# A pre-norm attention and top-1 MoE block: token rows sent to their experts from inside the combination, expert tiles unrolled, results scattered to the output

## The chip, the core and the metric

The kernel runs on one core of a Trainium2 chip. The metric is device time in microseconds of one execution. The core has five engines with queues of their own: TensorE (PE), VectorE (DVE), ScalarE (ACT), GpSimd (POOL) and SyncE (SP, here only a queue of transfers). They meet through semaphores. A tile is 128 rows.

## What is computed

The input is q, 2 x 2048 rows of 256, in fp32. Cut to what matters:

```python
x = x + attn(layernorm(x))      # 16 heads of 16, relative-position table clipped at +-128
x = x + moe(layernorm(x))

def moe(x):                      # 8 experts, 256 -> 1024 -> 256
    probs = softmax(x @ wr + br)
    top_p, top_i = top_k(probs, 2)
    gate = top_p[:, 0] / (top_p[:, 0] + top_p[:, 1])
    for e in range(8):
        hout = gelu(x @ w1[e] + b1[e]) @ w2[e] + b2[e]
        out += where(top_i[:, 0] == e, hout * gate, 0)
```

Each row goes through one expert only, the one with the largest logit; the second largest sets its gate.

## The kernel before

The program is a row of blocks with a barrier of all engines between: `project` (layer norm, q, k, v), `attend` (32 pairs of batch and head), `combine`, `route`, `experts`, `gather`. N = 4096 rows make NT = 32 tiles; ST = 16 is the number of tiles of one batch.

`attend` works through DRAM for the relative term: rows a_stage go out to `band_rows` and come back skewed as a_band (L446 stores, L457 loads, both on SP). At its start POOL issues zeros: to the two ends of the bands (L555), and five transfers to `x_slots` (L558), since slots that no row takes must hold something; then it makes the identity matrix (L90).

`combine` (L831) has ST iterations of B = 2 tiles, one of each batch. SP loads x (L870) and the turned context ct (L873); POOL adds the output bias to x (L902, xb); PE multiplies ct with Wo into po (L942); DVE adds po and xb to x1 (L971), takes statistics (L974, L978), a reciprocal (L990) and the normal rows xn (L994); PE turns them (L950, pn) and makes logits (L958, pl), which DVE stores with their bias (L986). SP stores x1 and xn to DRAM (L878 on). In every iteration ACT splits half of an expert's weights into an fp16 high part (L923, times 64) and DVE into a low part (L982): 16 halves, 8 experts, each raw half 1 MB loaded on the ACT queue.

`route` takes the logits of all rows: the maximum and the second, one-hot rows, ranks by matmul with a triangle of ones, a start for each expert rounded up to whole tiles, a slot for each row. Then SP loads the normal rows back and POOL scatters them, 128 rows an instruction, into `x_slots` (L1046). `owner` names the expert of each of 39 tiles.

`experts` (L1121) runs 20 pairs of tiles, the first and last apart and 18 in a loop (L1155) on every engine. PE: the two owners as register loads (L1230), up layer of both tiles (L1215, 48 matmuls of 128 columns each: high by high, low by high, high by low), turns of the next pair (L1204), down layer of both (L1226, 24 matmuls of 256 columns each). ACT makes gelu (L1266) and the high part of x (L1255), DVE the halves of gelu (L1288, L1290), the low part of x (L1279) and the result (L1297). SP loads slots (L1168) and stores results (L1172).

`gather` (L1305): POOL gathers each row's result by its slot (L1323), DVE multiplies it with the gate and adds x1 (L1332), SP stores the output (L1340).

Each engine's order is the order in which the code was written; there is no scheduler.

Of the kernel before, what the change touches and what calls it, by code (L numbers as in the profile page):

```python
# [15 lines left out]
P = 128  # L16
# [45 lines left out]
SLOTS = (SLOT_TILES + 1) * P  # L62
# [259 lines left out]
def scratch(nc):  # L322

    def dram(name, shape, dt):
# [12 lines left out]
        "x1": dram("x_attended", [N, E], fp32),  # L337
        "xn": dram("x_normal", [N, E], fp32),
        "xs": dram("x_slots", [SLOTS, E], fp32),
        "y": dram("y_slots", [SLOTS, E], fp32),  # L340
# [3 lines left out]
def attend(nc, hbm, v_all):  # L344

    with ExitStack() as ctx:
# [31 lines left out]
        ident_done, const_done, rel_in, zeros_done, zeros_stored, slots_zero = (  # L378
            sem(f"a_{n}") for n in ("ident_done", "const_done", "rel_in", "zeros_done", "zeros_stored", "slots_zero"))
# [30 lines left out]
        with nc.Block() as block:  # L410

            @block.sync
            def _(sp):
# [94 lines left out]
                for n in range(BH):  # L508
# [41 lines left out]
            def _(pool):  # L550
# [6 lines left out]
                for t in range(0, SLOTS, 8 * P):  # L557
                    pool.dma_start(hbm["xs"][t:t + 8 * P].rearrange("(p t) e -> p (t e)", p=P), zeros[:]).then_inc(slots_zero, 16)  # L558
# [54 lines left out]
                pool.wait_ge(slots_zero, 16 * (SLOTS // (8 * P)))  # L613
# [214 lines left out]
WS = 64.0  # L828


def combine(nc, io, hbm, w1, w2, logits):  # L831


    with ExitStack() as ctx:
# [3 lines left out]
        wo, wr = sb("c_wo", [P, 2, E]), sb("c_wr", [P, 2, NE])  # L838
        bo, br, eps = sb("c_bo", [P, E]), sb("c_br", [P, NE]), sb("c_eps", [P, 1])
        raw = [sb(f"c_raw{i}", [P, 2 * FI]) for i in range(2)]  # L840

        x, ct = sb("c_x", [P, 2, B, E]), sb("c_ct", [P, 2, B, 2, P])
        xb, x1, xn = sb("c_xb", [P, 2, B, E]), sb("c_x1", [P, 2, B, E]), sb("c_xn", [P, 2, B, E])
        stats, mv, sd, rs = sb("c_stats", [P, B, 6]), sb("c_mv", [P, B, 2]), sb("c_sd", [P, B]), sb("c_rs", [P, B])
        xnt = sb("c_xnt", [P, 2, B, 2, P])
        ps = lambda n, s: ctx.enter_context(nc.psum_tensor(n, s, fp32))
# [3 lines left out]
        ident_done, consts_in, eps_done = sem("c_ident_done"), sem("c_consts_in"), sem("c_eps_done")  # L850
        raw_in, hi_done, lo_done = [sem(f"c_raw_in{i}") for i in range(2)], sem("c_hi_done"), sem("c_lo_done")
        x_in, ct_in, stored = ([sem(f"c_{n}{k}") for k in range(2)] for n in ("x_in", "ct_in", "stored"))
        xb_done, o_done, x1_done, stats_done, mv_done, sd_done, rs_done, xn_done, turned, xnt_done, lp_done, l_done, tick = (
            sem(f"c_{n}") for n in ("xb", "o", "x1", "stats", "mv", "sd", "rs", "xn", "turned", "xnt", "lp", "l", "tick"))

        x_h = io["L0_attn_q"].rearrange("b (t p) e -> p t b e", p=P)
        rows = lambda name: hbm[name].rearrange("(b t p) e -> p t b e", p=P, b=B)
        ct_h = hbm["ct"].rearrange("b (m p) s -> p b m s", p=P)

        with nc.Block() as block:  # L860

            @block.sync
            def _(sp):
                sp.dma_start(wo[:], io["L0_attn_Wo"].rearrange("(c p) n -> p c n", p=P)).then_inc(consts_in, 16)
                sp.dma_start(bo[:], io["L0_attn_bo"].rearrange("(a n) -> a n", a=1).to_broadcast([P, E])).then_inc(consts_in, 16)

                def load(i):
                    k = i % 2
                    sem_wait(sp, xb_done, i - 1)
                    sp.dma_start(x[:, k], x_h[:, i]).then_inc(x_in[k], 16)  # L870
                    sem_wait(sp, o_done, i - 1)
                    for b in range(B):
                        sp.dma_start(ct[:, k, b], ct_h[:, b, :, i * P:(i + 1) * P]).then_inc(ct_in[k], 16)  # L873
# [12 lines left out]
                for i in range(ST):  # L886
                    if i + 2 < ST:
                        load(i + 2)
                    store(i)
# [487 lines left out]
```

## Time and profile before

| | us |
|---|---|
| median of 3 runs | 2235.93 (2235.86 to 2238.06) |
| profiled execution | 2236.37, its span 2234.5 |
| project | 0 to about 131 |
| attend | 133.8 to 1656.0 |
| combine | 1656.0 to 1808.4 |
| route | 1808.4 to 1869.3 |
| experts | 1869.3 to 2180.7 |
| gather | 2180.7 to 2234.5 |

Over the span PE is busy for 86%, DVE 71%, ACT 66%, POOL 55%. These shares are made by attention, two thirds of the time; in the last 578 us they differ from stage to stage, so the stages are read apart. The page's 40 slices show it: PE falls from 9 tenths to 5 and 2 in the slices of the combination and the route, returns to 9 with the experts and is 0 in the last slice, while the granted clock (PEclk) goes from 9 to 7, 6, 6, 5 and back to 9.

### The profile page before, as it was taken

What the parts mean: (1) busy time and instruction counts of PE and PEld (TensorE: products, weight loads), DVE (VectorE), ACT (ScalarE), POOL (GpSimd) and SP (SyncE); (2) the same over time, 40 slices, a digit from 0 to 9 for tenths busy, and PEclk for the clock granted to TensorE, in tenths of its full rate; (3) what the DMA queues carried; (4) which work ended last, traced back from release to release, by engine and by line L of the source; (5) the groups of instructions that cost most, each with busy time, mean ns of one, the idle gap of its engine ahead of it and who ended that gap; (6) DMA issues with size and microseconds to landing.
All of it is one profiled execution on the core that took longest, in us unless ns stands there. A gap on an engine that the chain in (4) does not pass through costs nothing. (4 is left out here: it accounts for less than half of the span.)

```text
span 2234.5 us, 42825 instructions
## 1 busy us (share of the span) xinstructions
PE 1930.8 (86%) x14195; PEld 841.2 (38%) x14196; DVE 1589.8 (71%) x2795; ACT 1481.1 (66%) x3059; POOL 1235.5 (55%) x1586
## 2 busy tenths in 40 slices
PE   6868999999999999999999999999955623999990
PEld 3521333333333333333333333333324423777770
DVE  3468899999999999999999999999106631333332
ACT  2212898999899989998999899989833311333330
POOL 3256677777777777777777777777202333000005
PEclk9965999999999999999999999999976656999995
DMA  4476676677667766777677667775427842111107
GB/s 111 150 213 222 159 197 190 186 199 189 196 187 195 196 193 187 193 197 194 187 190 194 198 186 189 198 196 174 125 81 232 255 159 81 34 32 38 38 26 228
DMA packets 341854, 368.41 MB, mean 165 GB/s; under 512 B 35168, under 2 KB 314160, under 8 KB 340912
## 3 DMA queue, kind: packets, MB, share of 16 engines
q1 hardware_dynamic: 326112, 331.56, 53.2%
q0 software_dynamic: 5072, 17.88, 2.5%
q10 hardware_dynamic: 10496, 16.78, 2.4%
q8 instruction: 94, 1.54, 0.3%
q14 instruction: 80, 0.66, 0.1%
HBM read 203.82 MB, written 153.92 MB: 160 GB/s over the span
## 5 line engine op out<-in xcount | busy, mean ns | idle before, releaser
L776 DVE TENSOR_REDUCE a_top<-a_m 128x1 f32<-128x512 f32 x2048 | 1272.7, 681 | 114.7 <-PE a_m L637 103.7
L761 ACT ACTIVATE a_p<-a_sc 128x512 f32<-128x512 f32 x2048 | 1109.8, 605 | 135.1 <-PE a_sc L658 54.7
L637 PE MATMUL a_m<-a_mk,a_mq 48*128 48x512 f16 x2048 | 724.9, 394 | 18.6 <-DVE a_top L776 18.5
L676 PE MATMUL a_o<-a_p,a_v 128*32 128x512 f32 x4096 | 546.5, 606 | 0.7 <-ACT a_p L761 0.7
L658 PE MATMUL a_sc<-a_ql,a_kk 51*128 51x512 f16 (+3 forms) x1280 | 414.1, 350 | 0.8 <-ACT a_p L761 0.5
L564 POOL TENSOR_SCALAR a_over<-a_diff 128x512 f32<-128x512 f32 (+2 forms) x384 | 365.0, 950 | 33.6
L658 PE MATMUL a_sc<-a_qr,a_kk 51*128 51x512 f16 (+3 forms) x1152 | 337.5, 346 | 0.2
L747 ACT ACTIVATE a_stage<-a_r 128x384 f32<-128x384 f32 x512 | 251.5, 491 | 81.0 <-PE a_r L630 64.7
L666 PE MATMUL a_sc<-a_ident,a_band 128*128 128x128 f32 x1472 | 273.7, 293 | 0.0
L637 PEld LDWEIGHTS a_m<-a_mk,a_mq 48*128 48x128 f16 x2048 | 191.6, 94 | 143.9 <-DVE a_top L776 87.3
L658 PEld LDWEIGHTS a_sc<-a_ql,a_kk 51*128 51x128 f16 x1280 | 116.9, 93 | 296.2 <-ACT a_p L761 232.7
L666 PEld LDWEIGHTS a_sc<-a_ident,a_band 128*128 128x128 f32 x1472 | 152.0, 141 | 186.3 <-issue 186.3
L1266 ACT ACTIVATE e_g<-e_ph,e_b 128x128 f32<-128x128 f32 x320 | 91.0, 369 | 189.2 <-PE e_ph L1215 189.2
L1323 POOL DMA_INDIRECT g_y<-y_slots,slot x32 | 33.5, 1046 | 321.2 <-PEq L1318 311.8
L630 PE MATMUL a_r<-a_rel,a_mq 48*128 48x384 f16 x512 | 171.6, 335 | 25.2 <-POOL a_ident L90 14.9
L658 PEld LDWEIGHTS a_sc<-a_qr,a_kk 51*128 51x128 f16 x1152 | 93.1, 94 | 265.0 <-ACT a_p L761 219.1
L566 POOL TENSOR_TENSOR a_fold<-a_over,a_stage 128x512 f32<-128x512 f32 x128 | 162.6, 1270 | 10.7
L562 POOL TENSOR_TENSOR a_diff<-a_stage 128x512 f32<-128x512 f32 x128 | 163.1, 1274 | 0.1
L562 POOL TENSOR_TENSOR a_diff<-a_fold 128x256 f32<-128x256 f32 (+1 forms) x256 | 151.2, 590 | 20.1
L1288 DVE CAST e_gh<-e_g 128x1024 f16<-128x1024 f32 x40 | 27.8, 694 | 152.3 <-ACT e_g L1266 152.3
L587 POOL TENSOR_TENSOR a_acc<-a_stage 128x4 f32<-128x4 f32 x128 | 26.3, 206 | 197.9 <-issue 172.2
L676 PEld LDWEIGHTS a_o<-a_p,a_v 128*32 128x32 f32 x4096 | 80.8, 108 | 116.8 <-issue 115.8
(163 smaller groups left out, 1997.6 us busy)
## 6 DMA issues: line engine op xcount, KB each, us to landing
band_rows<-a_stage SPq DMA_DIRECT2D x128, 764.0 KB, 4.7
a_band<-band_rows SPq DMA_DIRECT2D x128, 512.0 KB, 4.6
a_band<-band_rows SPq DMA_DIRECT2D x128, 256.0 KB, 5.6
c_raw<-in_L_ffn_w ACTq DMA_DIRECT2D x16, 1024.0 KB, 9.2
a_mq<-q_stack SPq DMA_DIRECT2D x64, 192.0 KB, 5.3
a_kk<-k_stack SPq DMA_DIRECT2D x64, 192.0 KB, 3.9
a_v<-v_all SPq DMA_DIRECT2D x32, 256.0 KB, 4.5
a_mk<-k_stack SPq DMA_DIRECT2D x64, 96.0 KB, 5.4
```

What stands on the lines that cost most here:

```text
L562: pool.tensor_tensor(diff[:, :, 0:w], a, b, ALU.subtract).then_inc(tree, 1)
L564: pool.tensor_scalar(over[:, :, 0:w], diff[:, :, 0:w], 0.0, None, ALU.max).then_inc(tree, 1)
L566: pool.tensor_tensor(to, over[:, :, 0:w], b, ALU.add).then_inc(tree, 1)
L630: pe.matmul(rb[:, 0:RW], mq[at, k, t * P:(t + 1) * P], rel[at], start=True, stop=True).then_inc(rel_out, 1)
L637: pe.matmul(ring[(4 * T + x) % 3][:], mq[at, k, t * P:(t + 1) * P], mk[at, k, c0:c0 + 4 * P], start=True, stop=True).then_inc(to_take, 1)
L658: mm = pe.matmul(to[:, (i0 - lo) * P:(i1 - lo) * P], kk[at, k, j * P:(j + 1) * P], q[at, k, c0:c0 + (i1 - i0) * P], start=i0 == lo, stop=T ...
L666: mm = pe.matmul(sc[(4 * (ST * n + j) + x) % 3][:, (i - 4 * bank) * P:(i - 4 * bank + 1) * P], band[:, i, c0:c0 + P], ident[:], start=Fals ...
L676: mm = pe.matmul(o[VC * g:VC * g + VC, :], v[:, k, j], pb[:, s % 2, 4 * P * g:4 * P * (g + 1)], start=j == 0, stop=True, skip_group_check= ...
L747: act.activation(stage[:, y % 2, t], rb[:, 0:RW], ACT.Copy).then_inc(evac, 1)
L761: act.activation(pb[:, s % 2, 4 * P * bank:4 * P * (bank + 1)], sc[u % 3][:], ACT.Exp, scale=SOFT).then_inc(exps, 1)
L776: dve.tensor_reduce(top[:, k, t, quarter_:quarter_ + 1], ring[(4 * T + x) % 3][:], AX.X, ALU.max).then_inc(taken, 1)
L1266: act.activation(g[:, k, n], ph[k][:, n], ACT.Gelu, bias=b1[:, ds(e[k] * IC + n, 1)], scale=1.0 / WS)\
```

## The change

**Start of attention.** The five transfers of zeros to `x_slots` (L558) go. POOL's queue there, before and then after (a_zeros is the tile of zeros, a_ident the identity):

```order
L551 MEMSET a_zeros 128x2048
L555 DMA band_rows<-a_zeros 128x16x128 [waits a_zeros_done]
L555 DMA band_rows<-a_zeros 128x16x128 x3
L558 DMA x_slots<-a_zeros 128x2048 x5
L88 MEMSET a_ident 128x128
L90 AFFINE_SELECT a_ident<-a_ident 128x128 [waits a_ident_done]
```

```order
L549 MEMSET a_zeros 128x2048
L553 DMA band_rows<-a_zeros 128x16x128 [waits a_zeros_done]
L553 DMA band_rows<-a_zeros 128x16x128 x3
L87 MEMSET a_ident 128x128
L89 AFFINE_SELECT a_ident<-a_ident 128x128 [waits a_ident_done]
```

The identity now stands right behind the bands' zeros.

**End of attention.** At head BH-2 of 32, SP issues `load_first`: Wo, bo, wr, br, b1 and the first four tiles of x, for the next block.

**Combination and route are one block.** Rows go out while the combination runs. A row of 260 floats holds x1, its mean, its reciprocal deviation, the gap between the best two logits and its number. Every expert has a region of N + 128 rows in DRAM (`x_rows`), so a row's place is known as soon as its rank among the rows so far is: `free` counts on. Two iterations (four tiles) form a group r: DVE `choose(r)` (9 small instructions, in iteration 2r+4), PE `rank(r)` (14 matmuls with bf16 ones) and DVE `place(r)` (5 small instructions, both in iteration 2r+5), POOL `send(r)` (4 indirect scatters). The rows stand in a ring of GR = 3 groups, and the first write into a group (`attended`, L1080, every even iteration) waits until the group three before has been sent. `normal(i-1)` stands behind `attended(i)` on DVE. Weights of 4 experts are split here, a half in every second iteration. Then SP fills the tail of each expert's last tile with zero rows whose number is N, beside the last sends.

DVE in the combination, before: one iteration and the head of the next (c_mv the statistics, w1h and w1l the high and low weights, c_pl the logits in PSUM).

```order
L978 BN_AGGR c_mv<-c_stats 128x2 [waits c_sd,c_stats]
L978 BN_AGGR c_mv<-c_stats 128x2
L982 SCALAR_TENSOR_TENSOR w1l<-c_raw,w1h 128x2048 [waits c_hi_done]
L986 TENSOR_TENSOR logits<-c_pl,c_br 128x2x8 [waits c_lp]
L990 RECIPROCAL c_rs<-c_sd 128x2 [waits c_sd]
L994 TENSOR_SCALAR c_xn<-c_x,c_mv,c_rs 128x256 [waits c_turned,c_rs]
L994 TENSOR_SCALAR c_xn<-c_x,c_mv,c_rs 128x256
L971 TENSOR_TENSOR c_x<-c_po,c_xb 128x512 [waits c_stored1,c_xb,c_o]
```

And after, from the statistics of iteration 5 to the head of iteration 6 (c_row is the ring of rows, c_pr the ranks, c_free the counters, c_slot the places, c_sent0 a landed send).

```order
L1086 BN_AGGR c_row<-c_stats 128x2
L1091 RECIPROCAL c_row<-c_sd 128x2 [waits c_sd]
L1095 TENSOR_SCALAR c_xn<-c_row 128x256 [waits c_turned,c_rs]
L1095 TENSOR_SCALAR c_xn<-c_row 128x256
L1100 TENSOR_TENSOR c_logits<-c_pl,first_br 128x16 [waits c_lp]
L1118 TENSOR_TENSOR c_at<-c_pr,c_free 128x32 [waits c_ranked]
L1119 TENSOR_TENSOR c_at<-c_at,c_oh 128x32 [waits c_step]
L1120 TENSOR_TENSOR c_free<-c_pr,c_free 128x8 [waits c_step]
L1121 TENSOR_REDUCE c_slotf<-c_at 128x4 [waits c_step]
L1122 CAST c_slot<-c_slotf 128x4 [waits c_step]
L1127 SCALAR_TENSOR_TENSOR w1l<-raw,w1h 128x2048 [waits hi_done]
L1080 TENSOR_TENSOR c_row<-c_po,x_tiles 128x2x256 [waits c_sent0,c_xb,c_o]
```

The normalising and the weights' split have changed places, the placing has come between, and the next x1 has a wait for a send.

**Experts.** 39 tiles are written out on every engine in place of the loop. SP loads rows of a tile into a ring of 8; POOL normalises them (x minus mean, times reciprocal deviation) and scatters each tile's results by the rows' numbers straight to the output, where a number of N or more is left out. The gate is 0.5 (1 + tanh(gap / 2)), tanh on ACT. The other four experts' weights are split at tiles 0, 2, 4 and 5. `gather` and its slots go.

PE's tile loop before, the end of a pair and the head of the next (e_ph the up layer's result, e_py the down layer's, w2l low weights, owner the table of experts):

```order
L1226 MATMUL e_py<-w2l,e_gh 128x256
L1155 UNCONDITIONAL_BRANCH
L1155 ISA
L1230 TENSOR_LOAD owner
L1230 ISA x3
L1230 TENSOR_LOAD owner
L1230 ISA x2
L69 ISA [waits e_xl_done]
L1215 ISA [waits e_g_done]
```

After, the end of a tile's up layer, the turns of the tile two on, and the head of the down layer of the tile before; then the end of that and the next tile's up layer:

```order
L1276 REGISTER_ALU
L1276 MATMUL e_ph<-e_xh,w1l 128x128
L1264 MATMUL e_px<-e_ident,x_tiles 128x128 [waits e_xl_done,e_xs_done]
L1264 MATMUL e_px<-e_ident,x_tiles 128x128
L1288 REGISTER_ALU [waits e_gl_done]
L1288 MATMUL e_py<-w2h,e_gh 128x256
```

```order
L1288 MATMUL e_py<-w2l,e_gh 128x256
L1296 TENSOR_LOAD owner
L1296 ISA x2
L1276 ISA [waits e_g_done,lo_done,e_xl_done]
L1276 MATMUL e_ph<-e_xh,w1h 128x128
L1276 REGISTER_ALU
```

One owner is loaded per tile, between a down layer and an up layer, and the branch is gone.

The diff, cut to these places:

```diff
@@ attend
-                for t in range(0, SLOTS, 8 * P):
-                    pool.dma_start(hbm["xs"][t:t + 8 * P].rearrange("(p t) e -> p (t e)", p=P), zeros[:]).then_inc(slots_zero, 16)
...
+                    if n == BH - 2:
+                        load_next(sp)
@@ combine, POOL
+                def send(r):
+                    k = r % GR
+                    pool.wait_ge(slot_done, r + 1)
+                    pool.wait_ge(gap_done, r + 1)
+                    pool.wait_ge(named, r + 1)
+                    for q in range(4):
+                        pool.indirect_dma_start(out=hbm["xs"], out_offset=bass.IndirectOffsetOnAxis(ap=slot[:, k, q:q + 1], axis=0),
+                                                in_=row[:, k, q], in_offset=None, bounds_check=SPARE - 1, oob_is_err=True).then_inc(sent[k], 16)
+                for r in range(GROUPS + 2):
+                    for i in (2 * r + 2, 2 * r + 3):
+                        if i < ST:
+                            bias(i)
+                    if r < GROUPS:
+                        name(r)
+                    if r >= 2:
+                        send(r - 2)
@@ combine, DVE
+                    if i % 2 == 0:
+                        sem_wait(dve, sent[i // 2 % GR], 64 * (i // 2 // GR))
+                    dve.tensor_tensor(to[:, :, 0:E], po[k][:], x[:, i % XR], ALU.add).then_inc(x1_done, 1)
...
+                for i in range(ST + 2):
+                    if i < ST:
+                        attended(i)
+                    if 1 <= i <= ST:
+                        normal(i - 1)
+                    if i >= 3:
+                        scored(i - 3)
+                    if i >= 4 and i % 2 == 0:
+                        choose(i // 2 - 2)
+                    if i >= 5 and i % 2 == 1:
+                        place((i - 5) // 2)
+                    if i < ST and i % 2 == 1:
+                        low(i)
@@ experts, SP
+                    if t >= RING - 2 and EARLY + t - RING + 3 < NE:
+                        load_weights(EARLY + t - RING + 3)
+                    first = sp.value_load(first_row[0:1, t:t + 1], min_val=0, max_val=SPARE)
+                    sem_wait(sp, stored[k], 16 * (t // RING))
+                    sp.dma_start(row[:, k], hbm["xs"][ds(first, P)]).then_inc(row_in[k], 16)
@@ experts, PE
-                    e = [pe.value_load(owner[0:1, ds(2 * i + k, 1)], min_val=0, max_val=NE - 1) for k in range(2)]
...
+                for t in range(T + 1):
+                    if t < T:
+                        e = pe.value_load(owner[0:1, t:t + 1], min_val=0, max_val=NE - 1)
+                        first[t] = up(t, e)
+                    if t + 2 < T:
+                        turn(t + 2)
+                    if t >= 1:
+                        down(t - 1, first.pop(t - 1))
```

## Rows read from the trace of the kernel before

**Rows 1.** Stages: window, us, busy of PE, PEld, DVE, ACT, POOL, clock, DMA, GB/s

```profile
133.80:1656.00 1522.20, 1469.42 (x10592) 475.71 (x10592) 1324.58 (x2244) 1300.51 (x2593) 1088.41 (x1452) 0.97 0.68 187
1656.00:1808.40 152.40, 85.97 (x320) 69.18 (x320) 82.14 (x161) 43.31 (x49) 37.48 (x34) 0.62 0.72 223
...
1869.30:2180.70 311.40, 275.62 (x2961) 236.19 (x2961) 105.28 (x160) 103.61 (x362) 0.46 (x2) 0.98 0.12 38
```

**Rows 2.** Timeline, attention's start: start, us, engine, instructions [idle before <-releaser]

```profile
140.58 2.67 POOL L558 DMA_DIRECT2D x_slots<-a_zeros  x5
174.07 0.49 ACT L747 ACTIVATE a_stage<-a_r 128x384 f32<-128x384 f32 x1 [12.92 <-DMA band_rows<-a_stage]
175.26 15.04 DVE L776 TENSOR_REDUCE a_top<-a_m 128x1 f32<-128x512 f32 x25 [9.04 <-PE a_m L637]
```

**Rows 3.** DMA view, window 134 to 180 us

```profile
DMA packets 4744, 13.63 MB, mean 296 GB/s; under 512 B 463, under 2 KB 2277, under 8 KB 4101
```

**Rows 4.** Timeline, start of the combination

```profile
1670.28 6.69 PE L942 MATMUL c_po<-c_wo,c_ct 128*128 128x256 f32 x16 [26.32 <-DMA c_br<-in_L_ffn_br]
1674.12 0.69 DVE L971 TENSOR_TENSOR c_x<-c_po,c_xb 128x512 f32<-128x512 f32 x1 [17.97 <-PE c_po L942]
```

**Rows 5.** The tile c_ct: its loads, from issue to landing

```profile
DMA to landing us min/median/max: 2.2/6.0/9.9
```

**Rows 6.** Timeline, iterations of the combination

```profile
1714.59 1.41 POOL L902 TENSOR_TENSOR c_xb<-c_x,c_bo 128x256 f32<-128x256 f32 x2 [8.93 <-DMA c_x<-in_L_attn_q]
1757.02 1.97 PE L942 MATMUL c_po<-c_wo,c_ct 128*128 128x256 f32 x8
1784.15 2.77 POOL L902 TENSOR_TENSOR c_xb<-c_x,c_bo 128x256 f32<-128x256 f32 x1
1787.31 0.68 DVE L971 TENSOR_TENSOR c_x<-c_po,c_xb 128x512 f32<-128x512 f32 x1
1787.45 1.11 PE L950 MATMUL c_pn<-c_ident,c_xn 128*128 128x128 f32 x4 [4.28 <-DVE c_xn L994]
1788.91 0.25 DVE L978 BATCH_NORM_AGGREGATE c_mv<-c_stats 128x2 f32<-128x6 f32 x2
1789.92 3.76 PE L942 MATMUL c_po<-c_wo,c_ct 128*128 128x256 f32 x8
1793.00 2.29 DVE L982 SCALAR_TENSOR_TENSOR w1l<-c_raw,w1h 128x2048 f16<-128x2048 f32 x1 [3.84 <-ACT w1h L923]
1795.48 0.73 DVE L994 TENSOR_SCALAR c_xn<-c_x,c_mv,c_rs 128x256 f32<-128x256 f32 x2
1796.13 0.68 DVE L971 TENSOR_TENSOR c_x<-c_po,c_xb 128x512 f32<-128x512 f32 x1
```

**Rows 7.** Timeline of the route: a small DVE operation and the scatters

```profile
1816.17 0.17 DVE L1101 TENSOR_TENSOR r_room<-r_cnt,r_rem 128x8 f32<-128x8 f32 x1
1863.74 0.97 POOL L1046 DMA_INDIRECT x_slots<-r_xn,slot  x1 [0.30 <-issue]
```

**Rows 8.** The tile x_slots, POOL: last scatters, from issue to landing

```profile
DMA to landing us min/median/max: 2.4/2.4/2.4
```

**Rows 9.** Timeline, start of the experts

```profile
1877.82 0.39 PE L1215 MATMUL e_ph<-e_xh,w1h 128*128 128x128 f16 x2 [0.73 <-DVE e_xl L1279]
```

**Rows 10.** Timeline of PE, one pair of the tile loop, and the loop's end

```profile
1998.42 0.33 PE L1215 MATMUL e_ph<-e_xh,w1h 128*128 128x128 f16 x2 [1.04 <-issue]
2006.17 0.65 PE L1204 MATMUL e_px<-e_ident,e_xs 128*128 128x128 f32 x4
2013.44 0.33 PE L1215 MATMUL e_ph<-e_xh,w1h 128*128 128x128 f16 x2 [1.03 <-issue]
...
2177.17 0.27 PE L1226 MATMUL e_py<-w2l,e_gh 128*128 x1
```

**Rows 11.** The owner's register loads on PE's queue: count, ns min/median/max, when

```profile
L1230 PEldq TENSOR_LOAD <-owner x40: 299/301/492, 1876.0 to 2162.5; - x40
```

**Rows 12.** Timeline of the gather: POOL beside DVE's two-input operations

```profile
2207.23 1.28 POOL L1323 DMA_INDIRECT g_y<-y_slots,slot  x1 [0.30 <-issue]
```

More of the change, by code:

```diff
@@ L882, in _ @@
                 load(0)
                 load(1)
[L884 to L891 removed]
+                sp.wait_ge(fill_done, 2)
@@ L1123, in experts @@
+                then(dve.tensor_scalar(rowf[:], rowf[:], float(SPARE), None, ALU.min))
+                dve.tensor_copy(first_row[:], rowf[:]).then_inc(tables, 1)
+                dve.wait_ge(tables, 2)
+def experts(nc, io, hbm, out, w1, w2, raw, raw_in, hi_done, lo_done, b1, owner, first_row, xs, ys):
     with ExitStack() as ctx:
@@ L1227, in down @@
                     mm.then_inc(y_done, 1)
-                def tiles(i, more):
-                    e = [pe.value_load(owner[0:1, ds(2 * i + k, 1)], min_val=0, max_val=NE - 1) for k in range(2)]
-                    first = [pe.snap(e[k] * (2 * 2 * FI)) for k in range(2)]
-                    for k in range(2):
-                        up(i, k, first[k])
-                    for k in range(2) if more else ():
-                        turn(i + 1, k)
-                    for k in range(2):
-                        down(i, k, first[k])
@@ L1240, in _ @@
-                for k in range(2):
-                    turn(0, k)
-                tile_pairs(pe, tiles)
+                for t in range(2):
+                    turn(t)
+                first = {}
+                for t in range(T + 1):
+                    if t < T:
[3 more added lines that the diff above has]
+                        turn(t + 2)
+                    if t >= 1:
+                        down(t - 1, first.pop(t - 1))
@@ new lines, in _ @@
+                act.activation(warm[:], b1[:, 0:1], ACT.Gelu)
+                for t in range(2):
+                    high(t)
+                for t in range(T):
+                    if t in split_at:
+                        high_weights(split_at[t])
+                    middle(t)
+                    act.wait_ge(row_in[t % RING], 16 * (t // RING + 1))
+                    sem_wait(act, gate_done, t - 3)
+                    act.activation(bend[:, t % 4:t % 4 + 1], row[:, t % RING, GAP:GAP + 1], ACT.Tanh, scale=0.5).then_inc(bend_done, 1)
+                    if t + 2 < T:
+                        high(t + 2)
@@ L1344, in build @@
+                for t in range(2):
+                    low(t)
+                for t in range(T + 1):
+                    if t in split_at:
+                        low_weights(split_at[t])
+                    if t < T:
+                        split(t)
+                    if t + 2 < T:
+                        low(t + 2)
+                    if t >= 1:
+                        finish(t - 1)
 def build(nc, io, out):
```

634 lines of the change are left out of this document (313 added, 321 removed).

## The prediction

> **What bounds the kernel now.** I read the table of stages first, then the timelines of the places that the change touches. In [rows 1] (PE, PEld, DVE, ACT and POOL busy, granted clock, DMA share, GB/s for each stage) attention takes 1522.2 of the 2234.5 us and PE is busy for 1469 of them; the change touches only its first 40 us and its last loads. The rest takes 578 us. In the combination PE is busy 86.0 of 152.4 us at a clock of 0.62: a chain, not an engine, sets it. Routing, 60.9 us between them, is a stage of small steps and scatters without matrix work. The experts are the one dense stage: PE 275.6 of 311.4 us at 0.98. The final gather has no PE work: 57.1 us lie between the last matmul [rows 10] and the end. So the change can save what no engine needs: the route, the gather, the starts of stages, the gaps of the tile loop. It pays in the combination, which takes over the scatters.
>
> **The change part by part.** Everything is counted against the profiled execution, 2236.4 us with a span of 2234.5; the median is 0.4 us lower, so nothing is corrected for.
>
> *Start of attention.* POOL loses five 1 MB transfers of zeros [rows 2], which make 5.24 of the 13.63 MB moved in the first 46 us [rows 3]. Beside them the first band store is late: ACT waits 12.92 us for it and DVE then 9.04 us [rows 2]. At 296 GB/s the 8.4 MB that stay need 28 us and not 46, so the waits can vanish; attention repeats one rhythm after that and keeps the shift. Bounds: 1.7 us (of POOL's 2.67 us of issues, what delayed PE's identity) to 12.9. I take DVE's: **−9**. The nine loads that SP gets two heads before the end stand behind the last band work of its queue; what follows there is the context's way out of the last heads, some 20 us later, which hides them, hence 0.
>
> *Start of the combination.* Before, PE starts when the last constant lands, and x1 of the first tile is reached 18.1 us into the stage [rows 4]. After, constants and x lie in SBUF, so only the two ct loads stand ahead: a landing of 2.2 to 9.9 us [rows 5] (4.4 taken with both issues, below the median of 6.0, since the weights' raw loads now wait for ct), and 3.84 us from PE's start to x1 [rows 4]. That is 8.2: **−10** (−4 to −11).
>
> *Iterations.* From x1 of tile 0 to x1 of tile 15 took 122.0 us [rows 4, 6], 8.14 each. After, DVE normalises tile i−1 only behind the statistics of tile i, so an iteration is a ring: x1, statistics and aggregates 1.85 us (1787.31 to 1789.16), normalising 0.92 (a reciprocal, then 0.73), and then PE's 6.23 us (1787.45 to 1793.68) before the next x1 [rows 6]. At this stretch's clock that is about 9.0; where PE runs warm, its projection alone is 1.8 shorter (1.97 and not 3.76 [rows 6]). I take 8.8 for an even iteration: PE idles part of each, as now. In odd iterations from i=5 DVE also places four tiles (five small operations of 0.17 [rows 7], 0.21 each with the wait between), and from i=6 on each even iteration's first DVE instruction waits until the scatters of the group three back, released by that very placing, have landed. Behind that wait stand x1, statistics and all that PE gets next. Only the split of a weight half (2.29 us [rows 6]) lies between. Up to the placing's end 1.85+0.95+0.25+1.05 = 4.1; four scatters at 0.97+0.30 [rows 7], stretched a little beside DVE, 4.1; landing 2.4 to 3 [rows 8]: about 11.4 (10.8 to 13). The first interval has no normalising (3.3), the second starts cold (7.5), three run at 8.4, then five odd at 11.4 and five even at 8.8: 3.3+7.5+25.1+57+44 = 136.9, **+15** (0 to +28). Four of eight experts' weights move out of this stage, and the stores of x1 and of the normal rows go; both were beside the chain.
>
> *After the last tile.* x1 of tile 15 to the experts' start: 73.1 us [rows 6, 9]. After: the last iteration 6.6, normalising 0.9, PE's transposes, logits and rank matmuls 4.5, then scoring, choosing and placing, 15 small DVE operations with waits, some 6: placing ends at +18. Behind it four scatters 5.1 and a landing of 2.4, or beside them eight tail fills on SP, some 0.9 each, and 2 for landing: 28, and 1.5 for the barrier. 29.5: **−43.6** (−36 to −47).
>
> *Start of the experts.* First matmul 8.55 us after the block's start [rows 9]; after, no load and turning of b1, but a register load, a row load, POOL's normalising and two turns: 6.1: **−2.4** (0 to −4).
>
> *Tile loop.* Before, a pair takes 15.02 us from first matmul to first matmul [rows 10]: two up layers 7.75, turns and two down layers 6.24, and 1.03 in which PE waits for its own sequencer (loop branch, two owner loads). 40 tiles: 299.6 us from 1877.82 to 2177.4 [rows 9, 10]. After, 39 unrolled tiles: up(t), turn(t+2), down(t−1). Half of 7.75+6.24 is 7.0. The loop branch is gone; one owner load of 0.30 [rows 11] stands ahead of each up layer, and the sequencer can run ahead of the last matmuls of a down layer, so I take 0 for it between 0 and 0.5. The waits: up(t) needs xl(t), ready one down layer and one up layer earlier; down(t−1) needs the halves of gelu(t−1), for which a turn, a down and an up layer (some 7 us) now lie between, where before it was an up layer or a down layer and the turns. ACT (103.6 us over 40 tiles [rows 1], 2.6 each, and a tanh), DVE (2.6 each by the same row, and two more operations) and POOL (one normalising, one scatter) stay far below 7. The four late weight splits (two halves of 2.3 us on DVE [rows 6], somewhat less on ACT) sit at tiles 0, 2, 4, 5, in those engines' slack; if that cover fails, POOL's normalising of tile 7 and 8 waits behind SP's weight loads and PE behind it. 39×7.0 = 273, and 2.5 for a cold start and one such bubble: 275.5: **−24** (−32 to −4).
>
> *End.* From the last matmul to the end 57.1 us [rows 10]. After: two DVE operations 1.1, a scatter 0.3, landing 2.4: 3.8: **−53.3** (−55 to −51).
>
> Sum −9−10+15−43.6−2.4−24−53.3 = −127.3: **2109 us**.
>
> **A rule weighed.** A scatter issued in the gather beside two-input DVE work took 1.28 us [rows 12] where one alone took 0.97 [rows 7]; a bias addition on POOL took 2.77 beside a weight split and 0.70 without [rows 6]. So POOL loses time, some 0.3 to 2.1 us an instruction, beside DVE. The Trainium skill (SBUF — State Buffer, section "SBUF: two separate sides") goes further: a transfer issued by GpSimd stays without descriptors until VectorE's instruction lets go of the shared port pair, about 3.1 us in place of 0.62. That rule speaks against moving scatters beside DVE; the 1.28 row does not bear it out, the 2.77 row resembles it.
>
> The owner load is 0.30 us here. The Trainium skill (DMA: Bandwidth & Descriptors, section "Latency and other measured facts") gives `tensor_load` a floor of 600 ns; were it exposed at that, the loop would have 12 us more than with the row's figure.
>
> **The rivals.** (A) The scatters are covered: POOL issues them at 0.97 and they land before DVE asks, iterations stay at 8.1 and the loop keeps 6.8 a tile. For it: 2.4 us of landing. Against: releaser and waiter stand one weight split apart in the order. 2109−15−8 = **2086**. (B) POOL is stretched as in the 2.77 row: two of each four scatters lie beside the split or the placing and lose 2.07: 4.1 in five groups, and 4 at the tail: 2109+25 = **2134**. (C) The loop doesn't do what it says: owner load or the down layer's wait takes 0.5 per tile, the rate stays at 7.51: 39×0.5 = +20, **2129**. For it: 1.03 us of sequencer idle per pair. (D) The wait at attention's start stays, bound by the band itself: +9, **2118**. (E) Slower than before: a wait in every tile lets the chip grant TensorE the lower clock, as in the combination, where eight matmuls of the projection take 3.76 us and warm ones 1.97 [rows 6]. A tile would cost 7.0×1.9 = 13.4, 6.4 more; over 39 tiles +250, **2359**. It decides against the change if more than half of the tiles (127 of 250) run so. Against it: 0.98 in this stage with about 1 us idle in 15 [rows 1, 10].
>
> **How the numbers follow.** Forecast (all terms as taken) 0.45; A 0.18; B 0.14; C 0.13; D 0.06; E 0.02; the rest, 0.02, is a mishap that eats the gain. The range takes A's and B's times with the bounds of the terms: 2080 to 2142; what is left out is E, and sums in which two rivals meet. 0.2% (4.5 us) is about what a measurement of this kernel can tell from no change; all cases but E and the rest lie far on the faster side: faster 0.97, same 0.01, slower 0.02.
>
> **What would show it.** Right: DVE's reduce in the first 45 us idles below 2 us; first x1 8 us into the combination; every second x1 from tile 6 on preceded by DVE idle of 2 to 4 us whose releaser is a scatter; x1 to x1 alternating about 9 and 11; 30 us from the last x1 to the experts; 7.0 us a tile at a clock near 1; some 4 us behind the last matmul. Wrong: no idle ahead of the even x1 (A), scatters of 2 us and more (B), a tile at 7.5 with idle ahead of each up layer (C), the clock below 0.9 in the experts (E). The largest single risks are the iteration ring and the tail, whose small operations I only count.

## The result and the profile after

The changed kernel takes 2110.36 us (median of 4 runs, 2108.92 to 2111.42); the kernel before took 2236.99 us beside it (2235.86 to 2238.24). The ratio is 0.9433, with a 95% interval of 0.9417 to 0.945. The profiled span fell from 2234.5 to 2108.8 us.

The table of stages of the changed kernel, with the columns of [rows 1]: attention, combination with route, and experts (to the last work on DVE).

```profile
133.70:1648.70 1515.00, 1470.12 (x10592) 475.38 (x10592) 1324.98 (x2244) 1300.00 (x2594) 1087.94 (x1448) 0.97 0.68 185
1648.70:1827.10 178.40, 96.68 (x433) 79.77 (x433) 83.28 (x283) 30.28 (x43) 66.20 (x84) 0.61 0.42 131
1827.10:2103.60 276.50, 266.61 (x2886) 231.08 (x2886) 144.80 (x242) 119.09 (x400) 100.03 (x79) 0.97 0.20 63
```

Combination and route took 152.4 + 60.9 us before and take 178.4 now, at a granted clock of 0.61 (0.62 and 0.50 before). PE's matmul time in the experts is nearly what it was (266.6 against 275.6 for one tile more), and the stage is 35 us shorter. Cut at the same marks as the prediction's sum, the two traces give:

| term | forecast | before | after | difference |
|---|---|---|---|---|
| start of attention (start of the combination) | −9 | 1656.0 | 1648.7 | −7.3 |
| block's start to first x1 | −10 | 18.1 | 6.4 | −11.7 |
| x1 of tile 0 to x1 of tile 15 | +15 | 122.0 | 145.1 | +23.1 |
| x1 of tile 15 to the experts' block | −43.6 | 73.14 | 26.95 | −46.2 |
| experts' block to first up layer | −2.4 | 8.55 | 6.4 | −2.1 |
| tile loop | −24 | 299.63 | 268.86 | −30.8 |
| last matmul to the end | −53.3 | 57.1 | 6.4 | −50.7 |
| sum | −127.3 | | | −125.7 |

The sum is right to 2 us, but two terms are off by 8 and 7 us in opposite directions. The experiments are mostly about those two.

**Start of attention** (timeline; start, us, engine, instruction, idle before and what ended it), beside [rows 2]:

```profile
135.83 4.67 POOL L553 DMA_DIRECT2D band_rows<-a_zeros  x4 [0.30 <-POOL a_zeros L549]
...
165.64 0.49 ACT L742 ACTIVATE a_stage<-a_r 128x384 f32<-128x384 f32 x1 [6.50 <-DMA band_rows<-a_stage]
...
166.83 28.79 DVE L771 TENSOR_REDUCE a_top<-a_m 128x1 f32<-128x512 f32 x48 [2.62 <-PE a_m L632]
```

The wait for the first band store is halved, not gone: ACT waits 6.50 us where it waited 12.92, and DVE 2.62 where it waited 9.04. DVE resumes at 166.83 in place of 175.26, 8.4 us earlier: 6.4 by the shorter wait, and 2.0 because its first reduce starts at 142.62 in place of 144.61, with the identity made earlier.

**Start of the combination** (timeline), beside [rows 4]: PE now waits for ct, for 1.72 us, and x1 follows 6.4 us after the block's start at 1648.69.

```profile
1651.48 5.21 PE L1038 MATMUL c_po<-first_wo,c_ct 128*128 128x256 f32 x16 [1.72 <-DMA c_ct<-ctx_turned]
...
1655.06 0.69 DVE L1080 TENSOR_TENSOR c_row<-c_po,x_tiles 128x512 f32<-128x512 f32 x1 [6.24 <-PE c_po L1038]
```

**One odd and one even iteration** (timeline), beside [rows 6]:

```profile
1693.24 0.17 DVE L1122 CAST c_slot<-c_slotf 128x4 uint32<-128x4 f32 x1
1693.32 2.28 DVE L1127 SCALAR_TENSOR_TENSOR w1l<-raw,w1h 128x2048 f16<-128x2048 f32 x1
...
1694.34 2.28 POOL L965 DMA_INDIRECT x_rows<-c_row,c_slot  x1 [8.01 <-DVE c_slot L1122]
...
1699.51 0.98 POOL L965 DMA_INDIRECT x_rows<-c_row,c_slot  x1 [0.30 <-issue]
...
1703.26 0.69 DVE L1080 TENSOR_TENSOR c_row<-c_po,x_tiles 128x512 f32<-128x512 f32 x1 [7.67 <-DMA x_rows<-c_row,c_slot]
...
1712.18 0.69 DVE L1080 TENSOR_TENSOR c_row<-c_po,x_tiles 128x512 f32<-128x512 f32 x1 [4.38 <-PE c_po L1038]
```

Follow one group. Its places are written at 1693.41. The first scatter starts 0.93 us later and ends at 1696.62, 1.02 us after the weights' split on DVE has ended (1695.60); the other three take 1.0 each. The last one is issued at 1699.51, and x1 of the even iteration starts 3.75 us after that, having waited 7.67 us with the scatters named as releaser. The same stands ahead of all five even iterations from tile 6 on (6.39 to 7.78 us). From x1 to x1 it is 13.5 us (1689.79 to 1703.26) and then 8.9, by turns.

**Tail** (timeline): eight fills on SP lie beside the last scatters, and the experts' block begins at 1827.11.

```profile
1816.02 9.03 SPq L922 DMA_DIRECT2D x_rows<-c_fill  x8
1820.84 0.98 POOL L965 DMA_INDIRECT x_rows<-c_row,c_slot  x1 [0.31 <-issue]
1827.11 0.20 POOL L87 MEMSET e_ident<- 128x128 f32 x1 [5.29 <-POOLq L900]
```

**Tile loop and end** (timeline of PE, POOL's last scatter, and the DRAIN that ends POOL's queue, from the view of line L1207: count, ns min/median/max, when), beside [rows 10]:

```profile
1833.53 0.39 PE L1276 MATMUL e_ph<-e_xh,w1h 128*128 128x128 f16 x2 [0.37 <-issue]
...
2065.15 0.30 PE L1276 MATMUL e_ph<-e_xh,w1h 128*128 128x128 f16 x2
...
2069.08 0.41 PE L1264 MATMUL e_px<-e_ident,x_tiles 128*128 128x128 f32 x2
2069.33 0.27 PE L1288 MATMUL e_py<-w2h,e_gh 128*128 x1
...
2071.96 0.33 PE L1276 MATMUL e_ph<-e_xh,w1h 128*128 128x128 f16 x2
...
2102.12 0.27 PE L1288 MATMUL e_py<-w2l,e_gh 128*128 x1
...
2104.34 0.97 POOL L1244 DMA_INDIRECT out<-first_wo,e_row  x1 [1.94 <-DVE first_wo L1374]
...
L1207 POOLq DRAIN  x1: 4431/4431/4431, 2104.1 to 2104.1; - x1
```

A tile takes 6.81 us here (2065.15 to 2071.96): up layer 3.93, turns 0.25, down layer 2.63, and no idle in brackets. The last scatter has landed at 2106.42; POOL's DRAIN ends at 2108.54, and the kernel 0.2 us later.

### The profile page after: what moved, and what is told of

Same layout as the page of the kernel before. It is cut to its first block and busy times, and to the rows that moved or that the text cites. A ratio compares the mean times of both kernels' runs of the same rounds, so it can differ in the third digit from the quotient of the medians.

```text
span 2108.8 us, 42654 instructions
## 1 busy us (share of the span) xinstructions
PE 1930.0 (92%) x14231; PEld 843.9 (40%) x14231; DVE 1607.7 (76%) x2929; ACT 1481.7 (70%) x3088; POOL 1297.2 (62%) x1639
## 5 line engine op out<-in xcount | busy, mean ns | idle before, releaser
L625 PE MATMUL a_r<-a_rel,a_mq 48*128 48x384 f16 x512 | 171.4, 335 | 16.3 <-POOL a_ident L89 12.4
L1322 ACT ACTIVATE e_g<-e_ph,b 128x128 f32<-128x128 f32 x312 | 88.9, 371 | 138.6 <-PE e_ph L1276 138.3
L558 POOL TENSOR_TENSOR a_diff<-a_fold 128x256 f32<-128x256 f32 (+1 forms) x256 | 151.6, 592 | 20.1
L558 POOL TENSOR_TENSOR a_diff<-a_stage 128x512 f32<-128x512 f32 x128 | 163.0, 1273 | 0.2
L1244 POOL DMA_INDIRECT out<-first_wo,e_row x39 | 44.3, 1137 | 150.6 <-DVE first_wo L1374 149.2
```

Of the source, the lines that this page charges most:

```text
L558: pool.tensor_tensor(diff[:, :, 0:w], a, b, ALU.subtract).then_inc(tree, 1)
L625: pe.matmul(rb[:, 0:RW], mq[at, k, t * P:(t + 1) * P], rel[at], start=True, stop=True).then_inc(rel_out, 1)
```

## Experiments on the combination

**A row ring of four groups.** One number changes.

```diff
-XR, GR = 4, 3
+XR, GR = 4, 4
```

> The changed kernel with a row ring of four groups in place of three, nothing else. Theory (the even iterations wait for scatters to land): the five waits of 6.4 to 7.8 us before x1 lose what lies beyond the normal rhythm, 13.5 goes to about 8.9 from x1 to x1 five times, so the combination is some 22 us shorter and the time about 2088 us. Rival (the scatters slow the stage itself, by POOL's or the transfers' load, and the wait is only where that shows): x1 to x1 stays above 11 us in these iterations and the time above 2098 us.

Measured 2088.53 us (2086.98 to 2094.76), 0.9351 of the kernel before (0.9331 to 0.9372). Two x1 in the timeline, of which the first had waited 7.67 us for scatters in the changed kernel:

```profile
1700.46 0.69 DVE L1080 TENSOR_TENSOR c_row<-c_po,x_tiles 128x512 f32<-128x512 f32 x1 [3.10 <-PE c_po L1038]
1710.22 0.69 DVE L1080 TENSOR_TENSOR c_row<-c_po,x_tiles 128x512 f32<-128x512 f32 x1 [3.97 <-PE c_po L1038]
```

No x1 waits for a scatter any more; from the first x1 to the last it is 121.5 us, as before the change. The scatters are as long as they were (2.25 to 2.29 us for the first of the groups placed beside a split, 1.0 for the others), so the wait alone cost the 23 us.

**The weights' split out of the scatters' way.**

```diff
-                    if i < ST and i % 2 == 1:
+                    if i < ST and i % 2 == 0:
                         low(i)
```

> The changed kernel with the low half of the weights' split moved from odd to even iterations on DVE, behind choosing, so that no split runs beside the first scatter of a group; ring of three as it is. Theory (the first scatter of each group takes 2.28 us because DVE's two-input split of 2.28 us keeps POOL out until it ends): all scatters take about 1.0 us, the even x1 follow 1.3 us earlier five times, about 2104 us. Rival (the first scatter after a pause is long by itself): it stays at 2.3 us and the time at 2110 us.

Measured 2109.76 us (2107.17 to 2112.87). Scatter and x1 of the first sent group, and the first two x1:

```profile
1656.20 0.69 DVE L1080 TENSOR_TENSOR c_row<-c_po,x_tiles 128x512 f32<-128x512 f32 x1 [6.50 <-PE c_po L1038]
1662.34 0.68 DVE L1080 TENSOR_TENSOR c_row<-c_po,x_tiles 128x512 f32<-128x512 f32 x1
...
1721.23 1.00 POOL L965 DMA_INDIRECT x_rows<-c_row,c_slot  x1 [11.28 <-DVE c_slot L1122]
...
1729.12 0.69 DVE L1080 TENSOR_TENSOR c_row<-c_po,x_tiles 128x512 f32<-128x512 f32 x1 [8.70 <-DMA x_rows<-c_row,c_slot]
```

The mechanism is the theory's: the first scatter of a group takes 1.0 us (1.14 the first time), and the long intervals are 12.0 to 12.3 us where they were 13.1 to 13.6 (the last one 10.9 against 12.2). The time is the rival's, and the trace says why: in tile 0 the split now stands ahead of the second x1 and waits 2.16 us for ACT's high half, so that x1 to x1 there takes 6.1 us and not 1.7. Of the 6.3 us that five groups give, the first iteration takes back 4.5; the expectation had left that out.

The Trainium skill (SBUF — State Buffer, section "SBUF: two separate sides") holds that a transfer issued by GpSimd gets no descriptors until VectorE's instruction lets go of the shared port pair. The two traces agree with that for a two-input operation on DVE: 2.28 us, ending 1.0 us behind the split, against 1.0 without one. The price here was 1.3 us a group.

**Constants loaded late.** The nine loads move from the end of attention to the start of the block.

```diff
+                load_first(sp, io, first, first_in, x, x_in)
                 load(0)
...
-            attend(nc, hbm, v_all, lambda sp: load_first(sp, io, first, first_in, x, x_in))
+            attend(nc, hbm, v_all, lambda sp: None)
```

> The changed kernel with its nine early loads (constants and four tiles of x) issued at the start of the combination, ahead of the ct loads, in place of the end of attention. Theory (the first x1 waits for what is loaded last): the first x1 goes from 6.4 us after the block's start to 15 to 18, 2119 to 2122 us. Rival (ct sets the start anyway): within 3 us, up to 2113 us.

Measured 2118.8 us (2115.52 to 2118.88). The first x1, in a block that begins at 1650.07:

```profile
1663.36 0.69 DVE L1081 TENSOR_TENSOR c_row<-c_po,x_tiles 128x512 f32<-128x512 f32 x1 [13.16 <-PE c_po L1039]
```

It comes after 13.3 us, 6.9 later than in the changed kernel and not quite the 15 to 18 that was expected; the time is 8.4 us longer. The rival's time falls. What PE waits for last is still ct, but ct is issued at 1654.74, behind the nine loads and 4.7 us into the block, where it was issued with the block's start, and then takes 2.0 us longer to come.

**The projection one tile ahead.** With the ring of four, PE projects tile i+1 before it turns tile i−1.

```diff
+                project(0)
                 for i in range(ST + 2):
-                    if i < ST:
-                        k = i % 2
...
+                    if i + 1 < ST:
+                        project(i + 1)
```

> The ring of four groups, and PE's projection of tile i+1 in front of the turns and logits of tiles i-1 and i-2. Theory (once the wait for scatters is gone an iteration is a ring: x1, statistics and normalising on DVE, then turns, logits and the next projection on PE, 8.6 us): with the projection taken out of the ring DVE's and PE's parts lie beside each other, 6.5 to 7.2 us from x1 to x1, 20 to 30 us off the 2088.5 of the ring of four: 2058 to 2069 us. Rival (PE's own work at the lower clock or the loads of ct set the iteration): 8 us and more, 2080 us and more.

Measured 2047.78 us (2045.44 to 2052.82), 0.9168 of the kernel before (0.9146 to 0.9189): 41 us off the ring of four, more than the theory asked. Three x1 in a row:

```profile
1699.48 0.68 DVE L1084 TENSOR_TENSOR c_row<-c_po,x_tiles 128x512 f32<-128x512 f32 x1
...
1704.35 0.68 DVE L1084 TENSOR_TENSOR c_row<-c_po,x_tiles 128x512 f32<-128x512 f32 x1
...
1711.88 0.68 DVE L1084 TENSOR_TENSOR c_row<-c_po,x_tiles 128x512 f32<-128x512 f32 x1
```

Two iterations take 12.4 us where they took 17.2 to 18, and from tile 4 on no x1 has idle time of DVE ahead of it. First to last x1 is 82.4 us against 121.5. So the iteration was a ring through DVE and PE, as the prediction had it; taken apart, DVE sets it: in the two iterations shown it idles once, 1.31 us for the ranks from PE. PE's granted clock in that stretch also rose, from 0.67 to 0.77; what share of the 41 us that has, no run shows. This is the fastest of all kernels here.

**Tail fills on two queues.** SP fills four experts' tails, ACT the other four, with the ring of four.

```diff
+                fill_tails(sp, range(0, NE // 2))
...
+                act.wait_ge(tail_done, 1)
+                fill_tails(act, range(NE // 2, NE))
```

> The ring of four groups, and the eight tail fills shared by the SP and the ACT queue, four each. Theory (the block's end is set by SP's row of eight fills, 9.0 us, and behind it by the last scatters, which are done some 2 to 3 us earlier): 2 to 3 us off 2088.5: about 2086 us. Rival (the last scatters' landing sets the end): 2088.5 us, no change.

Measured 2090.11 us (2083.99 to 2091.72), against 2088.53: the rival. Both queues issue in 3.8 us, and the block still ends when it did relative to the last scatter (the last line is from the view of line L905, where POOL's queue ends):

```profile
1790.02 3.83 ACTq L903 DMA_DIRECT2D x_rows<-c_fill  x4
1790.06 3.81 SPq L903 DMA_DIRECT2D x_rows<-c_fill  x4
...
1794.88 0.97 POOL L968 DMA_INDIRECT x_rows<-c_row,c_slot  x1 [0.30 <-issue]
...
1800.97 0.20 POOL L87 MEMSET e_ident<- 128x128 f32 x1 [5.13 <-POOLq L905]
...
L905 POOLq DRAIN  x1: 2677/2677/2677, 1798.1 to 1798.1; - x1
```

From the last x1 (1774.22) to the next block it is 26.75 us, 26.95 in the changed kernel. SP's fills were not what the block waited for alone. The 6.1 us between the start of the last scatter and the next block are 2.9 of landing (1797.76), 2.7 of a DRAIN at the end of POOL's queue (1798.05 to 1800.73), and some tenths around it. In the changed kernel the same DRAIN ended at 1826.32 and SP's last fill landed at 1826.69, so two ends lay within 0.4 us there, and taking one away could show no more than that.

## Experiments on attention's start

**The zeros put back.**

```diff
...
+                for t in range(0, 40 * P, 8 * P):
+                    pool.dma_start(hbm["zs"][t:t + 8 * P].rearrange("(p t) e -> p (t e)", p=P), zeros[:]).then_inc(slots_zero, 16)
                 make_ident(pool, ident, ident_done)
```

> The changed kernel with the five 1 MB transfers of zeros put back at the start of attention. Theory (attention starts earlier without them and keeps the shift): the combination starts 7.3 us later again, about 2117.5 us. Rival (attention takes the shift up, and its 7 us came from its end): the combination starts within 2 us of where it does now, 2110 to 2112 us.

Measured 2120.33 us (2119.0 to 2121.38), 10 us more than the changed kernel where 7.3 were expected. ACT's wait and the combination's start in its timeline:

```profile
174.76 0.49 ACT L746 ACTIVATE a_stage<-a_r 128x384 f32<-128x384 f32 x1 [13.53 <-DMA band_rows<-a_stage]
...
1657.60 0.20 POOL L87 MEMSET c_ident<- 128x128 f32 x1 [2.15 <-POOLq L407]
```

The wait is back, 13.53 us where the changed kernel has 6.50, and the combination starts 8.9 us later. Attention keeps a shift from its start to its end, 1480 us on.

## Experiments on the tile loop

**Pairs on PE alone.** PE goes back to two up layers, turns, two down layers; ACT and DVE keep the new order.

```diff
...
+                    first = [up(t, e[j]) for j, t in enumerate(pair)]
+                    for t in pair:
+                        if t + 2 < T:
+                            turn(t + 2)
+                    for j, t in enumerate(pair):
+                        down(t, first[j])
```

> The changed kernel with PE's tile loop written in pairs as before (two owners, two up layers, turns, two down layers), still unrolled. Theory (the loop gains by unrolling, which hides owner loads and drops the branch, and only 0.2 us a tile by the order of the layers): 6.8 goes to 6.85 to 7.0 us a tile, 2113 to 2118 us. Rival (the order of the layers brings the gain): 7.5 us a tile as before, 28 us more, about 2138 us.

Measured 2175.01 us (2174.3 to 2179.07). It answers nothing of the question, since the edit made a wait of its own; the waits from 1900 to 2100 us (total, times, longest) show it:

```profile
ACT e_xh L1313 <- PE e_px L1264: 35.4, 12, 3.1
...
PE e_py L1288 <- DVE e_gl L1357: 26.4, 12, 2.2
```

On ACT the high part of x of tile t+2 stands ahead of gelu of tile t+1, and in pairs PE makes it only after both up layers.

**Pairs on PE, ACT and DVE.**

> The changed kernel with the tile loop in pairs on PE, ACT and DVE alike, the order of the kernel before, but unrolled. It replaces the run with pairs on PE alone, in which ACT stood with the high part of x of a later tile ahead of the second tile's gelu, so that the down layer waited 2.2 us a pair. Theory (unrolling hides the owner loads and drops the branch; the order of the layers is worth 0.2 us a tile): 6.85 to 7.0 us a tile where the changed kernel has 6.8, 2113 to 2119 us. Rival (the order brings the gain): 7.5 us a tile, about 2138 us.

Measured 2143.09 us (2140.99 to 2146.47): the time is near the rival's, and the theory that unrolling brings the gain falls. A pair on PE:

```profile
2050.25 0.33 PE L1276 MATMUL e_ph<-e_xh,w1h 128*128 128x128 f16 x2 [0.52 <-issue]
2061.54 0.27 PE L1288 MATMUL e_py<-w2h,e_gh 128*128 x1 [0.23 <-DVE e_gl L1360]
2064.79 0.33 PE L1276 MATMUL e_ph<-e_xh,w1h 128*128 128x128 f16 x2 [0.47 <-issue]
```

It takes 14.54 us (up to 14.7 elsewhere), 7.3 a tile, between theory and rival: unrolling is worth at most 0.2 us a tile against 7.51, the order of the layers 0.5. The 33 us over the changed kernel are 20 of that, some 6 by a longer stop where the late weights are split (one pair takes 24.5 us; PE waits 7.58 us of it for gelu's low half), 2.7 by a later first up layer, and a rest not taken apart. But the waits in brackets add up to only 0.7 us a pair, and two tiles of the changed kernel take 1 us less. I formed two theories on where the owner loads come in.

**Owner loads apart**, in the pairs.

```diff
-                    e = [pe.value_load(owner[0:1, t:t + 1], min_val=0, max_val=NE - 1) for t in pair]
-                    first = [up(t, e[j]) for j, t in enumerate(pair)]
+                    first = []
+                    for t in pair:
+                        e = pe.value_load(owner[0:1, t:t + 1], min_val=0, max_val=NE - 1)
+                        first.append(up(t, e))
```

> The unrolled pairs on all engines, with each owner's load right ahead of its own up layer in place of both ahead of the first. Theory N (one load fits into the sequencer's lead over the matmuls, two in a row don't): no wait of 0.5 us ahead of the first up layer any more, 14.6 goes to about 14.2 us a pair, 2135 us where the pairs took 2143. Theory W (the second down layer waits 0.2 us for gelu's low half, and the sequencer, held at that wait, has no lead left when it comes to the loads): 0.3 us or more stay ahead of the first up layer behind that wait, none ahead of the second, 2138 to 2143 us.

Measured 2144.43 us (2142.99 to 2147.09). The first up layer of a pair, its second, and the first of the next pair:

```profile
1960.35 0.32 PE L1276 MATMUL e_ph<-e_xh,w1h 128*128 128x128 f16 x2
...
1965.04 0.33 PE L1276 MATMUL e_ph<-e_xh,w1h 128*128 128x128 f16 x2 [0.65 <-ACT e_g L1324]
...
1975.01 0.33 PE L1276 MATMUL e_ph<-e_xh,w1h 128*128 128x128 f16 x2
```

The wait has moved. None stands ahead of the first up layer, as theory N said, but one as long stands ahead of the second, behind the load that now lies between the two. The rows are the reverse of theory W's, and the time, not theory N's, lies 1.4 us above W's range. ACT is named as releaser, but that gelu belongs to the pair before and was long done; what is left is PE's own queue. A pair takes 14.66 us, as with both loads ahead: moving a load moves the wait and gains nothing.

**Two loads in a row, one tile behind.**

```diff
+                    if t % 2 == 0:
+                        for s in range(t, min(t + 2, T)):
+                            e[s] = pe.value_load(owner[0:1, s:s + 1], min_val=0, max_val=NE - 1)
...
```

> The changed kernel (down layer one tile behind) with two owners loaded in a row ahead of every second up layer in place of one ahead of each. Theory N (the number of loads in a row): about 0.5 us of wait ahead of every second up layer, 20 times, 10 us more than the changed kernel: 2120 us. Theory W (the lead is lost at the down layer's wait, which this order doesn't have): no wait ahead of the up layers, 2108 to 2113 us.

Measured 2113.64 us (2112.83 to 2114.01). Neither theory holds here either. The wait of N is there:

```profile
1959.92 0.33 PE L1276 MATMUL e_ph<-e_xh,w1h 128*128 128x128 f16 x2 [0.60 <-issue]
...
1973.43 0.33 PE L1276 MATMUL e_ph<-e_xh,w1h 128*128 128x128 f16 x2 [0.55 <-issue]
```

Yet two tiles take 13.5 us, no more than in the changed kernel without that wait, and the whole loop 268.0 us against 268.9; the 3.3 us more in time lie ahead of it. So a wait in this row is not time lost: some other limit sets the pace, and the second up layer runs the faster (3.2 us, the first 3.9). The limit that is left is PE's sequencer, which loads the owner and computes addresses ahead of most of the up layer's matmuls: 1209 register operations in the changed kernel's 39 up layers, 31 to 48 matmuls.

**Each owner loaded twice.**

```diff
+                        e = pe.value_load(owner[0:1, t:t + 1], min_val=0, max_val=NE - 1)
                         e = pe.value_load(owner[0:1, t:t + 1], min_val=0, max_val=NE - 1)
```

> The changed kernel with each owner loaded twice in a row on PE's queue. Theory S (PE's sequencer, which computes an address for most matmuls of the up layer and loads the owners, is what sets 6.8 us a tile): each load of 0.45 us with its register arithmetic costs its full time, 39 times 0.45 is 17 us, 2127 us. Theory H (the load lies in the sequencer's lead and PE's array sets the tile): no change, 2108 to 2114 us.

Measured 2135.55 us (2132.9 to 2138.75), 25 us more, above theory S's 2127. Two up layers in a row:

```profile
1965.02 0.33 PE L1276 MATMUL e_ph<-e_xh,w1h 128*128 128x128 f16 x2 [0.50 <-issue]
...
1972.48 0.33 PE L1276 MATMUL e_ph<-e_xh,w1h 128*128 128x128 f16 x2 [0.56 <-issue]
```

A tile takes 7.3 to 7.5 us: the second load costs 0.6 us, more than the 0.45 of its own rows (load 0.30, arithmetic 0.15). Nothing hides it; 0.5 of it shows as idle ahead of the up layer.

**Weights at fixed addresses.**

```diff
-                    first = pe.snap(e * (2 * 2 * FI))
+                    first = e * (2 * 2 * FI)
...
-                        e = pe.value_load(owner[0:1, t:t + 1], min_val=0, max_val=NE - 1)
-                        first[t] = up(t, e)
+                        first[t] = up(t, min(t // 5, NE - 1))
```

> The changed kernel with the up and down layers of tile t reading the weights of expert t // 5 (at most 7) from addresses fixed in the program: no owner load and no address arithmetic on PE, the same matmuls, and most rows go through another expert's weights. Theory S: the up layer falls from 3.9 us to the 2.6 us that the down layer takes for the same number of columns, 6.8 goes to about 5.5 us a tile, 50 us off, 2060 us. Theory H: 6.7 to 6.8 us a tile, at most 5 us off, 2105 us.

Measured 2070.49 us (2065.45 to 2070.92), 40 us less. One tile, from turns to turns:

```profile
1962.85 0.39 PE L1264 MATMUL e_px<-e_ident,x_tiles 128*128 128x128 f32 x2
1963.07 0.27 PE L1288 MATMUL e_py<-w2h,e_gh 128*128 128x256 f16 x1
...
1965.69 0.28 PE L1276 MATMUL e_ph<-e_xh,w1h 128*128 128x128 f16 x2
...
1968.37 0.39 PE L1264 MATMUL e_px<-e_ident,x_tiles 128*128 128x128 f32 x2
```

The up layer takes 2.68 us, the tile 5.52: theory S. The down layer, with as many register operations to a matmul but 256 columns in each, takes 2.62 us without them and 2.63 with. Over 39 tiles the difference is 50 us; some 10 of them are lost ahead of tile 8, where PE waits 7.0 us for rows and for gelu's low half (2.4 in the changed kernel) and the first up layer runs at the clock of 0.50 in both. The load and the address arithmetic go together here; that the load has half of the 1.3 us a tile is worked out from the run before, and no run takes the arithmetic away alone.

## Why the prediction was right, point by point

- **What bounds the kernel** held for what was saved and paid: the savings came from the route, the gather, the starts and the loop, and the combination paid. That PE itself fills the experts did not hold: with fixed addresses the same matmuls took 40 us less.
- **Start of attention**, −9 against −7.3: the mechanism is shown by putting the zeros back. The step that took the whole of DVE's 9.04 us was too large: 2.62 us of wait stay. By the trace's landings, the last of the bands' own four zeros arrives at 164.31 and the first band store, issued at 149.31, at 165.57 (174.00 before, beside the other five); that these zeros hold it up is read from that order and not tested.
- **Start of the combination**, −10 against −11.7: right, and the late constants give back 6.9 of it; the rest, two loads that stood behind ct and raw weights loaded beside it, has no run of its own. PE had ct 2.8 us into the block and not 4.4.
- **Iterations**, +15 against +23.1: the mechanism was right, and the ring of four shows that the wait alone made the difference. The term was mis-sized in the odd iterations, 11.4 forecast and 13.1 to 13.6 measured (the last 12.2): 0.9 us from the written places to the first scatter were not counted, the first scatter took 2.28 us beside the split and not 0.97 stretched a little, and from the last scatter's start to x1 it was 3.75 and not 2.4 to 3; the places were written 0.5 us sooner than taken. The idle ahead of the even x1, 2 to 4 us by the forecast's own sign, was 6.4 to 7.8. The even iterations, 8.8 forecast, took 8.9. Rival B named one of the causes, POOL held beside the split, with a price that was too high: one scatter in four lost 1.3 us, not two lost 2.07. The measured 145.1 lies between the forecast's 136.9 and its own.
- **After the last tile and start of the experts**, −46 against −48.3: right in size, with two errors inside. The last places were written 14.8 us after x1 and not 18; behind them it took 12.2 us to the next block and not 11.5, since the row of fills took 9.0 us and not 7.2, and POOL's DRAIN of 2.7 us, which the sum does not have, ends beside it.
- **Tile loop**, −24 against −30.8: here the step fails in its reason. It set 0 for the owner load because the sequencer "can run ahead" and gave the gain to the loop's branch and gaps. The runs show that one more load costs 0.6 us, that unrolling gives at most 0.2 us a tile, and that the order with the down layer one behind gives 0.5. A likely reason, argued and not shown, is that the wait for gelu's halves is over there when the sequencer reaches it, so that it is never held. How exactly the pairs lose a whole microsecond is not settled row by row. The 7.0 was too large by 0.2 a tile; its half of 6.24 still held a wait of 0.2 us a pair that the text had argued away. The bubble that the sum allowed for came: 10.96 us between the up layers of tiles 6 and 7, where ACT waited for raw weights and PE 2.36 us for gelu's low half.
- **End**, −53.3 against −50.7: two DVE operations took 1.1 us from the end of the last matmul, as forecast; the scatter started 0.8 later, and 4.5 us passed from there to the end, where the sum had 2.7 for both. Only 2.1 of them are landing; POOL's DRAIN, which the sum does not have, ends 2.1 us after that.

The number came out within 2 us because +8 and −7 cancelled; the range did not need that luck, the single figure did.

## What to carry to other kernels

When a ring of buffers is freed by a transfer, write down who releases it and how many steps lie between the release and the next use; here one more buffer was worth 22 us. Look for the ring that an in-order queue makes: moving one matmul group a step ahead gave 41 us. Before calling a matrix engine bound because it is busy, take the address arithmetic away once: a share of its "busy" may be its queue's. And look at what ends POOL's queue before you shorten another one beside it.

## What was not expected of the hardware

- PE counts as busy for 99% of the tile loop (208.8 of 210 us between 1890 and 2100), at a clock of 1.00, and the same matmuls run in 5.52 us a tile in place of 6.8 when their addresses are fixed and no owner is loaded. The up layer's 48 matmuls of 128 columns take 3.9 us with computed addresses and 2.7 without; the down layer's 24 of 256 columns take 2.6 with or without.
- A register load of 0.30 us in the trace costs 0.6 us on a queue whose sequencer is the limit, and idle time is no measure of it: the changed kernel shows none ahead of its up layers, two loads in a row ahead of every second one show 0.55 to 0.6 us, and two tiles take 13.5 to 13.6 us in both. The Trainium skill (DMA: Bandwidth & Descriptors, section "Latency and other measured facts") gives `tensor_load` about 600 ns as a floor; the row's duration is half of that; the measured cost, with the arithmetic behind the load, agrees.
- After its last scatter has landed, POOL's queue stands in a DRAIN at the end of the block: 2.68 us in the changed kernel and with the fills on two queues, and the kernel's own end is set by one that ends 2.1 us after the landing.
